# Attention scores from two float32r parts on 64-row halves, with the ring loads on GpSimd

### What is the reference?

```python
q = bitnet_linear(hidden_states, q_weight, q_scale)   # 32 heads x 16
k = bitnet_linear(hidden_states, k_weight, k_scale)   # 8 heads x 16, each shared by 4 query heads
scores = jnp.einsum('bhqd,bhkd->bhqk', q, k) / np.sqrt(HEAD_DIM)
attn = jax.nn.softmax(scores, axis=-1)
out = jnp.einsum('bhqk,bhkd->bhqd', attn, v)
```

### What does the change do?

Each value of q and k is split in two: ScalarE rounds it to float32r, VectorE takes the remainder in float32. Three products of parts (48 rows) and two rows of the maximum make 50 rows, so that two heads fit in the 128 rows of the array, at rows 0 and 64. The keys come into a ring of two groups and no longer all at once. The loads of the ring go from SyncE to GpSimd, whose loop over the groups is written out, as is TensorE's expert loop. The order within a step changes: both pairs of scores, two units, the values, two units.

```diff
-PARTS = 3
-Q_PARTS_OF = (3, 2, 1)
-KROWS = sum(Q_PARTS_OF) * DH
-AROWS = KROWS + PARTS
+PARTS = 2
+SIDE = 64
+SROWS = 3 * DH
+AROWS = SROWS + PARTS
...
+        def max_unit(u):
+            pair, side = divmod(u, 2)
+            return side, pair // TT, (pair // 2) % (TT // 2), pair % 2
...
+            def load_q(g, par, half):
+                parts = q_parts_d[bass.ds(g, 1), half].rearrange("g a d h n -> (g a d) (h n)")
+                for side in range(2):
+                    heads = parts[:, side * (G // 2) * HALF:(side + 1) * (G // 2) * HALF]
+                    ring = q_ring[side * SIDE:side * SIDE + SROWS, par, half].rearrange("p h n -> p (h n)")
+                    pool.dma_start(ring[0:DH], heads[0:DH]).then_inc(q_in[par][half], 16)
+                    pool.dma_start(ring[DH:SROWS], heads).then_inc(q_in[par][half], 16)
+            def load_k(g, par):
+                rows_of = k_parts_d[:, bass.ds(g * DH, DH), :]
+                for side in range(2):
+                    ring = k_ring[side * SIDE:side * SIDE + SROWS, par, :]
+                    pool.dma_start(ring[0:DH], rows_of[1]).then_inc(k_in[par], 16)
+                    pool.dma_start(ring[DH:SROWS], rows_of[0].unsqueeze(0).to_broadcast([2, DH, S]))\
+                        .then_inc(k_in[par], 16)
+            def load_max(g, par, half):
+                pool.wait_ge(max_parts, g * 2 + half + 1)
+                for side in range(2):
+                    pool.dma_start(q_ring[side * SIDE + SROWS:side * SIDE + AROWS, par, half]
+                                 .rearrange("p h n -> p (h n)"), mparts[side * 16:(side + 1) * 16, half, :])\
+                        .then_inc(max_row_in[half], 16)
+            pool.wait_ge(w_sums, 1)
+            for b in range(2):
+                pool.wait_ge(parts_out[b], 64)
+            load_k(0, 0)
+            for half in range(2):
+                load_q(0, 0, half)
+            load_k(1, 1)
...
+            def group(g, par, first=False, last=False, loads=True):
+                load_max(g, par, 1)
+                if not first:
+                    pool.wait_ge(pv_done, g * 16)
+                    if 2 * g - 1 > 0:
+                        pool.wait_ge(oT_ready, 2 * g - 1)
+                    if g < NKV - 1:
+                        group_v(g + 1, 1 - par, g + 3, 1)
+                    divide(g - 1, 1 - par, 1)
+                if loads:
+                    pool.wait_ge(scores, g * 32 + 16)
+                    load_q(g + 2, par, 0)
+                if not last:
+                    load_max(g + 1, 1 - par, 0)
+                divide(g, par, 0)
+                if loads:
+                    pool.wait_ge(scores, g * 32 + 32)
+                    load_k(g + 2, par)
+                    load_q(g + 2, par, 1)
...
-                nc.scalar.activation(part_of(n, 0), zq[n % 3], ACT.Copy).then_inc(high_ready, 1)
-                act.wait_ge(rest_ready, n + 1)
-                nc.scalar.activation(part_of(n, 1), zq[n % 3], ACT.Copy).then_inc(mid_ready, 1)
+                nc.scalar.activation(part_of(n, 0).bitcast(f32r), zq[n % 3], ACT.Copy).then_inc(high_ready, 1)
...
-                V.tensor_tensor(zq[n % 3], zq[n % 3], part_of(n, 0), ALU.subtract).then_inc(rest_ready, 1)
...
-                V.tensor_tensor(part_of(n, 2), zq[n % 3], part_of(n, 1), ALU.subtract).then_inc(parts_ready, 1)
+                V.tensor_tensor(part_of(n, 1), zq[n % 3], part_of(n, 0), ALU.subtract).then_inc(parts_ready, 1)
...
-                        T.matmul(bank, q_ring[0:KROWS, par, half, hd, (t % 4) * P:(t % 4 + 1) * P],
-                                 keys(g, 0, KROWS, kh * HALF, HALF), start=True, stop=True).then_inc(max_slot, 1)
+                        r = slice(side * SIDE, side * SIDE + SROWS)
+                        T.matmul(bank, q_ring[r, par, half, h, t * P:(t + 1) * P],
+                                 k_ring[r, par, kh * HALF:(kh + 1) * HALF],
+                                 start=True, stop=True).then_inc(max_slot, 1)
...
-                for j in range(2):
-                    last = T.matmul(ps[:, 2 * i + j, :], keys(g, 0, AROWS, kt * P, P),
-                                    q_ring[0:AROWS, par, half, 2 * i + j, :],
-                                    start=True, stop=True)
+                for side in range(2):
+                    r = slice(side * SIDE, side * SIDE + AROWS)
+                    last = T.matmul(ps[:, 2 * i + side, :], k_ring[r, par, kt * P:(kt + 1) * P],
+                                    q_ring[r, par, half, i, :], start=True, stop=True)
...
                 for s in range(16):
                     score(g, par, s, 0, first)
-                    slots(2)
                     score(g, par, s, 1, first)
                     slots(2)
                     if s > 0:
                         pv(g, par, s - 1, first)
                     elif not first:
                         pv(g - 1, 1 - par, 15)
+                    slots(2)
...
-            with pe.Fori(0, (TILES - 5) // UNROLL) as i:
-                e = expert_of(i * UNROLL + 2)
-                for n in range(UNROLL):
-                    e = expert_step(i * UNROLL + (n + 2), n % 2, e)
-            j = 2 + (TILES - 5) // UNROLL * UNROLL
-            e = expert_of(j)
-            for j in range(j, TILES - 3):
+            e = expert_of(2)
+            for j in range(2, TILES - 3):
                 e = expert_step(j, j % 2, e)
```

More of the change, by code:

```diff
@@ L43 @@
 LATE = E - TT * D // (KC * 2 * I)
-UNROLL = 6
 SHARED_BANKS = (4, 5, 3, 1, 2, 0, 7, 6)
@@ L51, in build @@
 def build(nc, x, wqkv, wo, qk_scale, v_scale, o_scale, gate, wgu, wd, sgu, sd, c, wmod, out):
-    f32, bf16, i32 = mybir.dt.float32, mybir.dt.bfloat16, mybir.dt.int32
+    f32, f32r, bf16, i32 = mybir.dt.float32, mybir.dt.float32r, mybir.dt.bfloat16, mybir.dt.int32
     ALU, ACT, AX = mybir.AluOpType, mybir.ActivationFunctionType, mybir.AxisListType.X
@@ L64, in sem @@
             return ctx.enter_context(nc.semaphore(name))
-        q_parts_d = nc.dram_tensor("q_parts_d", [NKV, PARTS, DH, G, S], bf16).ap()
-        k_parts_d = nc.dram_tensor("k_parts_d", [PARTS, KV, S], bf16).ap()
+        q_parts_d = nc.dram_tensor("q_parts_d", [NKV, 2, PARTS, DH, G, HALF], f32).ap()
+        k_parts_d = nc.dram_tensor("k_parts_d", [PARTS, KV, S], f32).ap()
         o_d = nc.dram_tensor("o_d", [NKV, 2, G, 2 * DH, HALF], f32).ap()
@@ L76, in build @@
         wgu_sb = sb("wgu_sb", [P, E, KC * 2 * I])
+        with nc.sbuf_tensor("q_ring", [P, 4096], f32r) as q_rows, nc.sbuf_tensor("k_ring", [P, 2048], f32r) as k_rows:
+            q_ring = q_rows[:].rearrange("p (b f h n) -> p b f h n", b=2, f=2, h=G // 2)
+            k_ring = k_rows[:].rearrange("p (b n) -> p b n", b=2)
         r1 = sb("r1", [P, 12288])
@@ L86, in build @@
         ident = sb("ident", [P, P])
-        identb = sb("identb", [P, P], bf16)
         before = sb("before", [P, P])
@@ L101, in build @@
         q_mask = [tmp[:, 2, :], wgu_flat[:, 3584:4096]]
-        parts_st = wgu_flat[:, 1024:2560].bitcast(bf16).rearrange("p (b a n) -> p b a n", b=2, a=PARTS)
-        mod_rows = wgu_flat[0:64, 2560:3072]
+        parts_st = wgu_flat[:, 1024:3072].rearrange("p (b a n) -> p b a n", b=2, a=PARTS)
+        mod_rows = wgu_flat[0:64, 3072:3584]
         sum_rows = r1[0:96, 8704:8960]
@@ L110, in build @@
         hT = r3[:].rearrange("p (k n) -> p k n", k=KC)
-        q_ring = r1[:, 0:4096].bitcast(bf16).rearrange("p (b f h n) -> p b f h n", b=2, f=2, h=G)
-        k_all = r1[:, 4096:8192].bitcast(bf16).rearrange("p (h n) -> p h n", h=NKV)
         ov = r1[:, 8192:9216].rearrange("p (b n) -> p b n", b=2)
@@ L150, in build @@
         mxc = rt[:, 0:16]
[L151 to L154, removed]
+        mcols = rt[:, 16:48].rearrange("p (s a n) -> p s a n", s=2, a=PARTS)
+        mparts = rt[0:PARTS * 16, 72:328].rearrange("p (b n) -> p b n", b=2)
+        sums = rt[:, 328:360].rearrange("p (b n) -> p b n", b=2)
         c_flat = c_bc[:].rearrange("p k n -> p (k n)")
@@ L188, in build @@
         mask_ready, clean_ready = sem("mask_ready"), sem("clean_ready")
-        high_ready, rest_ready, mid_ready = sem("high_ready"), sem("rest_ready"), sem("mid_ready")
+        high_ready = sem("high_ready")
         parts_out = [sem("parts_out0"), sem("parts_out1")]
-        k_in = sem("k_in")
+        k_in = [sem("k_in0"), sem("k_in1")]
         q_in = [[sem(f"q_in{b}{h}") for h in range(2)] for b in range(2)]
         max_row_in = [sem("max_row_in0"), sem("max_row_in1")]
-        k_ones, identb_ready = sem("k_ones"), sem("identb_ready")
+        k_ones = sem("k_ones")
         max_slot, max_read = sem("max_slot"), sem("max_read")
@@ L252, in _ @@
             sp.dma_start(gate_sb[:], gate).then_inc(gate_in, 16)
[L254 to L268, removed]
             def store_o(g, half):
@@ L314, in _, with group @@
                     dst = (k_parts_d[:, r, cols].rearrange("a p n -> p a n") if m == 0 else
```

(116 more changed lines are left out.)

### What does the profiler show before the change?

One profiled execution on the slowest core, in us unless ns is written; L12 is line 12 of the kernel. 1 busy time (PEld: TensorE's weight loads), 2 busy tenths in 40 slices (PEclk: granted clock), 3 DMA queues, 4 the chain that ended last, 5 costly groups with the idle time before them and its releaser, 6 DMA issues.

```text
span 778.0 us, 11172 instructions
## 1 busy us (share of the span) xinstructions
PE 706.8 (91%) x3173; PEld 290.7 (37%) x3174; DVE 518.7 (67%) x1042; ACT 364.8 (47%) x466; POOL 119.7 (15%) x118
## 2 busy tenths in 40 slices
PE   3996877999999999999999999995899999999993
PEld 2442352222222222222222222142564456676641
DVE  5682888888888888888888886049523134444335
ACT  2670305666766666666666667802420023333311
POOL 4000505000101001010010100125305200000055
PEclk9998898999999999999999999999669999999997
DMA  8658115310212402124024240052203325445255
GB/s 323 263 123 141 41 37 174 143 35 23 76 50 80 160 22 75 49 74 165 22 75 150 66 166 25 32 213 85 108 1 135 116 88 149 148 136 160 96 159 191
DMA packets 42426, 85.07 MB, mean 109 GB/s; under 512 B 9312, under 2 KB 19424, under 8 KB 40736
## 3 DMA queue, kind: packets, MB, share of 16 engines
q1 hardware_dynamic: 31744, 49.59, 21.0%
q0 software_dynamic: 6192, 27.00, 9.8%
q10 hardware_dynamic: 4464, 8.13, 2.8%
HBM read 53.71 MB, written 30.80 MB: 109 GB/s over the span
## 4 chain that ended last, share of the span: by engine, by line
PE 70%; DVE 12%; DMA 6%; issue 5%; ACT 3%; POOL 3%; SPq 1%; DVEq 0%; POOLq 0%; ACTq 0%
PE ps L1115 20%; PE ps L1271 14%; PE ps L1234 14%; PE ps L1256 13%; DVE mxh L866 6%; PE ps L1434 3%; DMA sgu_sb<-in_wqkv 2%; POOL wgu_sb L536 2%; PE ps L1408 2%; DMA r<-q_parts_d 1%; PE ps L1428 1%; DVE tmp L959 1%; ACT rx L631 1%; DMA r<-inv_d 1%; DMA wgu_sb<-moe_d,pos 1%
## 5 line engine op out<-in xcount | busy, mean ns | idle before, releaser
L866 DVE TENSOR_REDUCE mxh<-ps 128x1 f32<-128x512 f32 x512 | 319.7, 683 | 58.5 <-PE ps L1234 53.4
L631 ACT ACTIVATE rx<-ps 128x1024 f32<-128x1024 f32 x256 | 249.3, 1021 | 123.5 <-PE ps L1256 122.5
L1234 PE MATMUL ps<-r 96*128 (+1 forms) x512 | 172.8, 390 | 19.4 <-DVE mxh L866 13.1
L1256 PE MATMUL ps<-r 99*128 99x512 bf16 x512 | 154.3, 384 | 2.2 <-issue 1.5
L1271 PE MATMUL ps<-rx,r 128*32 128x512 f32 x1024 | 136.4, 605 | 0.7 <-ACT rx L631 0.7
L1234 PEld LDWEIGHTS ps<-r 96*128 96x128 bf16 x512 | 49.8, 97 | 136.1 <-DVE mxh L866 84.8
L1115 PE MATMUL ps<-r,sgu_sb 128*128 128x512 f32 x208 | 98.3, 633 | 2.0 <-ACT r L658 2.0
L1256 PEld LDWEIGHTS ps<-r 99*128 (+1 forms) x512 | 39.0, 97 | 128.4 <-ACT rx L631 58.9
L480 POOL TENSOR_TENSOR r<-r (+1 forms) x16 | 20.2, 1262 | 358.0 <-DMA r<-inv_d 358.0
L1058 DVE TENSOR_SCALAR r<-ps,mcol 128x128 f32<-128x128 f32 x124 | 42.2, 403 | 32.9 <-PE ps L1408 32.9
L1115 PEld LDWEIGHTS ps<-r,sgu_sb 128*128 128x128 f32 x208 | 42.2, 206 | 53.8 <-issue 51.2
(11 more groups left out here) (182 smaller groups left out, 500.0 us busy)
## 6 DMA issues: line engine op xcount, KB each, us to landing
r<-rows_d SPq DMA_DIRECT2D x31, 256.0 KB, 2.8
moe_d<-r ACTq DMA_DIRECT2D x31, 256.0 KB, 2.1
rows_d<-c_bc POOLq DMA_DIRECT2D x3, 2560.0 KB, 11.6
wgu_sb<-in_wmod SPq DMA_DIRECT2D x1, 4096.0 KB, 26.1
o_d<-r SPq DMA_DIRECT2D x16, 256.0 KB, 2.2
r<-in_wd SPq DMA_DIRECT2D x1, 4096.0 KB, 13.2
q_parts_d<-wgu_sb SPq DMA_DIRECT2D x16, 192.0 KB, 2.8
r<-q_parts_d SPq DMA_DIRECT2D x16, 192.0 KB, 3.4
```

The source lines that it names most:

```text
L631: nc.scalar.activation(probs[:, (2 * s + i) % 4, :], ps[:, 2 * i:2 * i + 2, :].rearrange("p b n -> p (b n)"), ACT.Exp, scale=DH ** -0.5).t ...
L866: V.reduce_max(mxh[:, half, u:u + 1], bank, AX).then_inc(max_read, 1)
L1234: T.matmul(bank, q_ring[0:KROWS, par, half, hd, (t % 4) * P:(t % 4 + 1) * P], keys(g, 0, KROWS, kh * HALF, HALF), start=True, stop=True).t ...
L1256: last = T.matmul(ps[:, 2 * i + j, :], keys(g, 0, AROWS, kt * P, P), q_ring[0:AROWS, par, half, 2 * i + j, :], start=True, stop=True)
```

### How long did it take before?

| | |
|---|---|
| median of three runs | 779.49 us (778.58 to 780.8) |
| profiled execution's own time | 779.6 us |
| its span | 778.0 us |
| TensorE matmul busy | 706.8 us (91%) |
| VectorE busy | 518.7 us (67%) |
| ScalarE busy | 364.8 us (47%) |
| GpSimd busy | 119.7 us (15%) |
| mean granted clock of TensorE | 0.957 |
| chain that ended last | TensorE 70%, VectorE 12%, DMA 6%, issue 5% |

### What was expected?

TensorE was taken to pace the kernel, with VectorE becoming the loop's limit after the change. Gains of 35 (loop), 4 (load of q), 2 (residuals) and 2 us (expert loop) made 43 us, so 736 us, range 718 to 766.

### Faster or slower?

Change in run time: -3.5%.

The changed kernel took 751.85 us (median of four runs, 749.47 to 753.56) against 779.04 us for the kernel before on the same chip: a ratio of 0.965, with a 95% interval of 0.9616 to 0.9683. The profiled execution took 753.56 us with a span of 751.8 us. So it is faster by 27 us, where 43 us were forecast.

The account below looks back on a forecast made before the run.

Parts of the forecast that it names:

- 0.37 us a step: Attention loop: gain in each of about 117 steps with maxima once VectorE becomes the limit, giving 43 us.
- the 8 us: Attention loop: loss to handoffs over three banks and the longer chain of loads in GpSimd's order, taken off 43 us.
- 736 us: Whole kernel: the predicted time, after a total gain of 43 us.
- 6 us from an earlier load of q and fewer remainders: Before the loop: 4 us from a shortened load of q, 2 us from one residual fewer in three late units.
- the 4.8 us that TensorE lost to issue: Expert loop: the only time the written-out loop can take from; 2 us of gain counted.
- The way to a slower kernel: Attention loop: float32r at 1.0 us a side-by-side set, step 5 us, kernel about 1,040 us; chance of slower 0.10.
- The 0.22 us that the forecast gave a pair: Attention loop: cost of two side-by-side score or maximum matmuls if one streams as a bf16 one does.
- 35 were counted: Attention loop: gain in us left of 43 us after about 8 us for handoffs and the load chain.
- a falling clock: TensorE's new gaps could lower the clock and slow the matmuls; given little weight, as a slowed engine is busy again.

### Why was the prediction right in direction and too hopeful by 16 us?

**The main cause of the gain.** Most of the gain is a shorter step of the attention loop, which the new order and the side-by-side pairs give together: twelve half groups in the middle of the loop took 273.25 us instead of 292.47, 19.2 us of the 26.2 that the span lost, and a step went from 2.93 to 2.70 us. The forecast said that TensorE paces the attention loop, that two matmuls side by side on 64 rows would cost what one bf16 matmul did, and that VectorE would then set the step. So it looked in the right place, but it credited the pairs alone, and runs with either part alone show that this is wrong. With the kernel before in the new order (values between two pairs of units, both scores together) the step was 2.83 us and the same twelve half groups 283.76 us. With all of the change but the new order, it was 2.94 us and 291.91 us. So the order alone gave 8.7 us, the rest of the change alone 0.6 us, and both 19.2 us. Without the first of the twelve, in which TensorE's granted clock was 0.91 in the run with the old order (25.72 us, the others 24.0 to 24.4), it is 8.1, 2.2 and 17.8 us. The order cuts VectorE's wait, and only then is TensorE full and the pairs worth much.

**Why the old order holds the pairs back.** VectorE has three banks in stock, three maxima of 0.62 us or 1.86 us. The last unit of a step goes out just when a bank comes free. From there TensorE works without a gap until VectorE has the next unit, and that time is compared with the 1.86 us. In the old order the values and a pair of scores lie in it: 2.31 us in the kernel before and 2.32 us with the pairs side by side, and VectorE waits 0.45 us in both. The pair of scores became 0.11 us shorter, but the unit that waited for the bank kept TensorE 0.10 us longer (its weight load alone takes 0.18 us instead of 0.10). In the new order only the values lie in it: 2.08 us, and VectorE waits 0.21 us. The forecast took the sum of TensorE's matmuls for the limit, where a circle of waits through three banks was. That two orders change the wait is shown; that the values and the three banks make the last 0.21 us is argued from the rows, since the run with half of the values fell to 1.2 GHz and a fourth bank was not tried.

**The term that was mis-sized: 0.37 us a step.** It assumed VectorE at 2.56 us a step with no wait, 43 us over the 117 steps with maxima, and took 8 us off the whole loop for handoffs: 35 us. Measured was 0.23 us from one step to another, since 0.21 us of wait stands in every step, and 0.20 us over the 96 steps of the twelve half groups. Over 117 steps that is 27 or 23 us, so the 8 us should have been 16 to 20.

**What the forecast missed: 8.6 us given back to a DMA wait.** Writing GpSimd's loop out moved two loads of later weights, 3 MB, to the start of the seventh group, where the sums of the sixth are stored and fetched. The fetch of 8 KB of sums released VectorE after 17.00 us, VectorE stood 7.66 us and TensorE 7.13 us, TensorE's granted clock was 0.50 from 417 to 421 us right behind the wait, and that half group took 31.19 us. With the two loads alone put back behind the next division it took 22.55 us, and the kernel 739.39 us, 0.9516 of the kernel before (0.9487 to 0.9545). After the mis-sized step this is the largest piece between 736 us and 751.85 us. The Trainium skill, "DMA: Bandwidth & Descriptors", section "Issuing engines are not separate DMA queues", says that transfers of all issuing engines run on the same 16 DMA engines and interleave. The trace agrees: the small fetch, issued by SyncE, took 17.00 us beside GpSimd's loads and at most 6.5 us without them.

**Ahead of the loop.** The forecast had 6 us from an earlier load of q and fewer remainders. It was 9.8 us up to the first copy of a maximum (112.56 to 102.77 us): the first row maximum starts at 66.02 us instead of 71.72, right behind TensorE's earlier work and with no load on the chain, which is 5.7 us; the other 4.1 us are in the three late units of the projection, where the chain loses one rounding on ScalarE (0.64 us) and one remainder on VectorE (0.70 us) in each. In the other traces that copy starts at 111.06 us with the old parts and at 100.35 to 102.79 us with the new. Then 3.3 us went back at the start of the loop, where TensorE ran at 1.2 GHz (granted clock 0.50) and a step took 4.16 us. The clock at this place differs between kernels and runs (the same stage took 28.5 to 34.1 us in five traces), so no run shows this piece to be the change's own.

**The expert loop.** The forecast allowed 2 us, from the 4.8 us that TensorE lost to issue. From the first to the last down projection the tiles took 107.6 us in both traces with the hardware loop and 101.0 to 101.2 us in all with the loop written out: 6.4 us. The down projections of the kernel before and after, with their first and last start, and the row of one transpose in the kernel after:

```profile
L1434 PE MATMUL ps<-r x62: 592/592/593, 632.8 to 740.4; 128*128 x62
L1434 PE MATMUL ps<-r x62: 592/592/593, 608.9 to 710.1; 128*128 x62
...
L1428 PE MATMUL ps<-ident,r 128*128 128x128 f32 x31 | 9.6, 311 | 0.8 <-DVE r L1068 0.3 <-issue 0.3
```

The idle time before this transpose fell from 5.7 us to 0.8. The forecast took the 4.8 us for all that the loop could give; the stage gave 6.4 us.

Against that, the stretch from the last down projection to the end is 4.1 us longer (41.7 instead of 37.6 us), and 41.6 and 41.9 us in two more kernels with the loops written out. The extra time lies after the last work that the trace shows (GpSimd's last piece ends at about 743.9 us of 751.8, before at 773.9 of 778.0). Whether the written-out loops bring it, and which of them, was not tried.

**The price of float32r.** The way to a slower kernel was that float32r costs what the float32 value matmuls do, 1.0 us for a set. It doesn't: four score matmuls pass in 0.47 us, against 0.86 us for four bf16 ones in the kernel before with the new order. The 0.22 us that the forecast gave a pair holds within such a row of four (0.24 us); a pair right behind the values takes 0.33 us. The Trainium skill, "TensorEngine Tiling (Array Packing)", section "Key Properties", says that different tiles can run weight loads and matmuls in parallel; the trace agrees, with 0.47 us for four where the full-height bf16 ones took 0.86.

**The sum.** The stages that changed are, against the kernel before: 9.8 us less up to the first copy, 3.3 more at the loop's start, 19.2 less in twelve half groups, 6.9 more in the half group with the wait, 3.0 less to the end of attention, 2.1 less up to the experts (a stage that varies by 6 us between traces), 6.4 less in the experts, 4.1 more at the end. Together 26.2 us, the difference of the spans. The whole loop, from the first copy to the output projection, gave 12.0 us where 35 were counted, and the stretch ahead of it and the experts gave 8.2 us more than counted. That the total is off by only 16 us is in part luck.

### What carries over to other kernels?

Where two engines feed each other through a few banks, don't take the sum of one engine's work as the limit: take the unit that goes out just when a bank comes free, add up what its engine does until the next unit, and compare it with the stock of the other engine. Here long foreign work right behind such a unit showed as a wait though the rest was made cheaper, and moving it alone was worth more than making the rest cheaper alone. And where a loop is written out or loads change their issuing engine, look at each large load that moved, and at which small load that someone waits for stands beside it.

### What did the runs show of the hardware that was not expected?

- Less work can come with a lower clock. In the one execution with half of the value matmuls' columns left out, TensorE was granted 1.2 GHz from 130 to 500 us, a step took 3.30 us instead of 2.70 and the kernel 812.72 us instead of 751.85, although the records show TensorE busy for 59.64 of 60 us. The loop of the changed kernel starts at 0.50 too, but is at 1.00 from 130 us. The forecast had put a falling clock aside with the remark that a slowed engine is busy again; the run shows that busy by the records and granted the full clock are two things.
- Float32r matmuls over 50 rows and 512 columns ran two at once on different row halves: 0.47 us for four, where four bf16 ones over 99 rows took 0.86 us.
- The program with the loops written out ended 7.9 us after its last visible work, the one with loops 4.1 us after; the cause is open.
